# Expert stages of a five-block transformer kernel: two sets of dump places and two counters for scattered results, first weights ahead of the rows, the tile table behind the last positions

## Chip, cores, metric

The kernel runs on one core of a Trainium2 chip. The metric is the device time of one execution in microseconds, as the median of several runs.

## What is computed

The input is x, 8 batches of 512 tokens of width 128, float32. Six residual steps follow one another, each on a layer norm of x:

```
x = x + 0.5 * proto_ffn(norm(x))        # 2 of 32 prototypes, rank 16
x = x + attn0(norm(x))                  # windowed, selected and compressed keys, 16 heads
x = x + 0.5 * proto_ffn(norm(x))
x = x + 0.5 * moe(norm(x))              # 8 experts, best 2 a token
x = x + attn1(norm(x))                  # latent attention, 8 heads
x = x + 0.5 * moe(norm(x))
```

The change is about `moe`, which comes twice with the same weights:

```
logits = einsum('btd,ed->bte', tokens, gate_w) + gate_b
weights, expert_ixs = top_k(logits, 2)
weights = softmax(weights, axis=1)
for e in range(8):
    h = relu(einsum('btd,fd->btf', tokens, w1[e]) + b1[e])     # 128 -> 512
    y = einsum('btf,df->btd', h, w2[e]) + b2[e]                # 512 -> 128
    results = results + gate_per_expert[..., e:e+1] * y
```

## The kernel before

**The order of the stages.** The light part runs the first three steps and the first gate, batch by batch in four lanes that overlap. Then comes the first expert stage, `moe(0)`, on all batches together, then the second attention together with the second gate, then the second expert stage, `moe(1)`, and last the addition of its results. Each engine's program is written out by hand, in order; the engines meet at semaphores.

**From tokens to tiles.** For each batch, `positions` (VectorE) counts the tokens per expert and works out where in the DRAM buffer `xrow[r]` each of its two copies belongs: expert e owns the rows from e*4096 on. `scatter` (GpSimd) then sends eight indirect transfers of 128 rows. A row is 129 numbers wide; the last one, column D, holds the place in `yrow` to which the result of that row goes. Beforehand `xrow` is filled with empty rows whose column D points at one tile of dump places behind the 8192 result rows. `tile_table` (VectorE) turns the counts of all batches into a table of NT = 23 tiles of TS = 512 rows: the expert and the first row of each. It stands behind the last batch's gate weights (`weights_of_two`). Tiles that no expert fills are read from a region of empty rows.

**The expert stage, one iteration a tile.** Tiles are numbered n = r*23 + j.

- SP: `load_tile` reads the tile's expert from the table, loads its split weights (`wt`, 1 MB) and biases (`bcol`), then the 512 rows (`xt`). There are TRING = 4 slots. The weights of tile n+4 wait until tile n's `yT` is done (L565), the rows until its `xTl` is. At the head of a stage SP first waits for the table and then for all input scatters.
- TensorE transposes the rows and runs three products per split matmul: `hidden(n, c)` for four chunks c of 128, with `down(n-1, c)` of the tile before between them. `turn_back(n-2)` follows chunk 1, and `turn_rows(n+1)` chunk 2.
- ScalarE: `rows_high` writes the rounded rows `xTh`, `hidden` the ReLU `hf` and half of the roundings `hh`, `result` the bias step `yT`.
- VectorE: `rows_low(n+1)` behind chunk 2 copies column D into `goal[n % 4]` (L1716) and writes the rest `xTl` (L1717). `hidden_split` writes `hl`. `result(n-2)` behind chunk 1 copies the turned result into `yt`, of two slots (L1736).
- GpSimd: for each tile, four indirect transfers of 128 rows of 512 bytes from `yt` to `yrow`, at the places in `goal` (L663).

**The waits on the results.** Every result transfer adds 16 to one semaphore, `y_out`. These wait for it:

```
pool.wait_ge(y_out, 16 * T * n)                  # GpSimd, before tile n: tile n-1 landed
dve.wait_ge(y_out, 16 * T * (n - TRING + 1))     # goal of tile n: tile n-4 landed
dve.wait_ge(y_out, 16 * T * (n - 1))             # yt of tile n: tile n-2 landed
```

All others wait for a whole stage: SP before it reads the results back, `attention_setup` and the second table.

Of the kernel before, what the change touches and what calls it, by code (L numbers as in the profile page):

```python
# [17 lines left out]
P = 128  # L18
# [46 lines left out]
WCOLS = 4 * F  # L65

RW = D + 1
NPLACE = 2 * NB * S
NRES = NPLACE + TS
TRING = 4  # L70
# [91 lines left out]
C_FOUR = C_BASE + E  # L162
NCONST = C_FOUR + 2 * NCMP
DELTA_W = 2 * TOPK
# [21 lines left out]
def constants():  # L186
# [33 lines left out]
    c[:, C_BASE:C_BASE + E] = CAP * np.arange(E)  # L220
    c[:, C_FOUR:C_FOUR + 2 * NCMP] = np.tile(np.eye(2 * NCMP), (CT, 1))
    return c

# [10 lines left out]
def build(nc, dram, out):  # L234
    with ExitStack() as ctx:
# [40 lines left out]
        full = sb("full", [P, E, CAP // TS])  # L276
        jump = sb("jump", [P, E])
        after, hop = sb("after", [P, NT, E]), sb("hop", [P, NT, E])
        place = sb("place", [P, NB * 2 + 1, T], U32)
        tabf, tab = sb("tabf", [P, 2, NT]), sb("tab", [P, 2 * NT], I32)  # L280
# [107 lines left out]
        with ExitStack() as scope:  # L388
            mlane, glane = Lane("m_", bank=SIDE), Lane("g_", bank=SIDE)
            glane.gate_parts("g_")  # L390
            glane.xn_again = sb("g_xn_again", [P, T, RW])[:]
            PT = sb("PT", [P, 2, HQ, S])
            ks, cqs = sb("ks", [KS, 2, H1, S], F32R), sb("cqs", [KS, 2, 3, S], F32R)
            inv0, off, onum = sb("inv0", [P, S]), sb("off", [P, S]), sb("onum", [P, S])
            oT = sb("oT", [P, NQ, S])
            cqT, cqR = sb("cqT", [3 * DC, S]), sb("cqR", [3 * DC, S], F32R)
            kT, kR = sb("kT", [P, 2, S]), sb("kR", [KS, S], F32R)
            ckt = sb("ckt", [P, 2, T, DC])
            nm = sb("nm", [P, 2, NQ, T, HQ])
            gy = sb("gy", [P, 2, 2, T, D])  # L400

        with ExitStack() as scope:
# [37 lines left out]
            sem("pTs_psum"), sem("pTs_ready"))  # L440
        comb_psum, comb_ready, o_psum, bo_ready = (sem("comb_psum"), sem("comb_ready"), sem("o_psum"),
                                                   sem("bo_ready"))

# [9 lines left out]
        mh_psum, hf_ready, hh_ready, hl_ready = sem("mh_psum"), sem("hf_ready"), sem("hh_ready"), sem("hl_ready")  # L453
        my_psum, yT_ready, yt_psum, yt_ready, y_out = (sem("my_psum"), sem("yT_ready"), sem("yt_psum"),
                                                       sem("yt_ready"), sem("y_out"))
        gathered = [sem(f"gathered{k}") for k in range(4)]

        combined, bO_ready = sem("combined"), sem("bO_ready")
        cq_psum, cq_ready, cqT_ready, kr_psum, kr_ready, ckt_psum, ckt_ready = (
# [20 lines left out]

        G_LG, G_PM, G_MX, G_TOT, G_RANK, G_NUM = 0, T * E, T * E + P, T * E + P + 2, T * E + P + 4, 2 * T * E + P + 4

        def run(make, n_items, delta, steps, before=None):
# [44 lines left out]
        def _(sp):  # L528
# [30 lines left out]

            def load_tile(r, j):  # L560
                n = r * NT + j
                e = sp.value_load(tab[0:1, j:j + 1], min_val=0, max_val=E - 1)
                if n >= TRING:
                    sp.wait_ge(my_psum, n - TRING + 1)
                    sp.wait_ge(yT_ready, n - TRING + 1)  # L565
                sp.dma_start(wt[:, n % TRING, :].bitcast(F32),
                             wsplit[bass.ds(e, 1)].rearrange("e p c -> p (e c)").bitcast(F32)).then_inc(tile_in[n % TRING], 16)
                sp.dma_start(bcol[:, n % TRING, :],
                             dram["bcol"][bass.ds(e, 1)].rearrange("e p c -> p (e c)")).then_inc(tile_in[n % TRING], 16)
                at = sp.value_load(tab[0:1, NT + j:NT + j + 1], min_val=0, max_val=DUMP)  # L570
                if n >= TRING:
                    sp.wait_ge(xTl_ready, n - TRING + 1)
                sp.dma_start(flat(xt[:, n % TRING]),
                             xrow[r][bass.ds(at, TS), :].rearrange("(p t) d -> p (t d)", t=T)).then_inc(tile_in[n % TRING], 16)

            for r in range(2):
                sp.wait_ge(table_ready, r + 1)
                for k in range(NL):
                    done = [b for b in range(NB) if b % NL == k]
                    sp.wait_ge(scattered[k], 128 * len(done) * (r + 1))  # L580
                for j in range(NT):
                    load_tile(r, j)
                sp.wait_ge(y_out, 16 * T * NT * (r + 1))
                if r == 0:
                    for b in range(NB):
                        if b >= 2:
                            sp.wait_ge(combined, 3 * (b - 1))
                        load_results(sp, b, gy[:, b % 2], gathered[b % 2])
# [10 lines left out]
        def _(pool):  # L599
# [37 lines left out]
            def light_lane(b):  # L637
                for _ in range(NSA_AT + 1):
                    yield
                pool.wait_ge(norm["n_"].xn_ready, T * (b + 1))  # L640
                nc.gpsimd.tensor_tensor(x[:, b], x[:, b], over_tiles(row("bo"), D), ALU.add).then_inc(bo_ready, 1)
                yield
# [12 lines left out]
            def moe(r):  # L655
                for j in range(NT):
                    n = r * NT + j
                    pool.wait_ge(yt_ready, n + 1)

                    if n > 0:  # L660
                        pool.wait_ge(y_out, 16 * T * n)
                    for t in range(T):
                        nc.gpsimd.indirect_dma_start(  # L663
                            out=yrow,
                            out_offset=bass.IndirectOffsetOnAxis(ap=goal[:, n % TRING, t:t + 1], axis=0),
                            in_=yt[:, n % 2, t, :], in_offset=None).then_inc(y_out, 16)

# [3 lines left out]
            def side(b):  # L671
# [11 lines left out]
                pool.wait_ge(norm["m_"].xn_ready, T * (b + 1))  # L683
                nc.gpsimd.tensor_tensor(x[:, b], x[:, b], over_tiles(bOb[:], D), ALU.add).then_inc(bO_ready, 1)
                yield from idle(14 - 5)
# [657 lines left out]
        def _(dve):  # L1343
# [182 lines left out]
            def nsa(lane, b):  # L1526
# [73 lines left out]
                dve.wait_ge(o_psum, b + 1)  # L1600
                dve.wait_ge(bo_ready, b + 1)
                xb = flat(x[:, b])
# [31 lines left out]
            def positions(lane, n):  # L1634
# [9 lines left out]
                nc.vector.tensor_copy(pos[:, b, :], flat(lane.posf[:])).then_inc(pos_ready, 1)  # L1644
                nc.vector.tensor_scalar(lane.nm1[:], o[:, G_MX:G_MX + 2], -1.0, None, ALU.mult).then_inc(nm1_ready, 1)

            def weights_of_two(lane, n):
# [23 lines left out]
            def tile_table(r):  # L1671

                dve.wait_ge(pos_ready, NB * (r + 1))
                dve.wait_ge(gk_ready, NB * (r + 1))
                nt = CAP // TS
# [3 lines left out]
                link(nc.vector.tensor_reduce(ntile[:], full[:], X, ALU.add))  # L1679
                nc.vector.tensor_copy(last[:, 0:1], ntile[:, 0:1])  # L1680
                link(nc.vector.tensor_scalar(jump[:], ntile[:], float(-TS), float(CAP), ALU.mult, ALU.add))
                for e in range(1, E):
                    link(nc.vector.tensor_tensor(last[:, e:e + 1], last[:, e - 1:e], ntile[:, e:e + 1], ALU.add))
                link(nc.vector.memset(jump[:, E - 1:E], BIG))
                link(nc.vector.tensor_tensor(after[:], const[:, C_TILE:C_TILE + NT].unsqueeze(2).to_broadcast([P, NT, E]),
# [6 lines left out]
                if r > 0:  # L1692

                    dve.wait_ge(y_out, 16 * T * NT)
                nc.vector.tensor_copy(tab[:], flat(tabf[:])).then_inc(table_ready, 1)
# [14 lines left out]
            def moe(r):  # L1710
                def rows_low(n):
                    dve.wait_ge(xTh_ready, n + 1)

                    if n >= TRING:
                        dve.wait_ge(y_out, 16 * T * (n - TRING + 1))
                    nc.vector.tensor_copy(goal[:, n % TRING, :], xt[:, n % TRING, :, D].bitcast(U32))  # L1716
                    nc.vector.tensor_tensor(xTl[:, n % 2, :], ps[:, 0, :], xTh[:, n % 2, :].bitcast(F32),  # L1717
# [14 lines left out]
                def result(n):  # L1732
                    dve.wait_ge(yt_psum, n + 1)
                    if n >= 2:
                        dve.wait_ge(y_out, 16 * T * (n - 1))
                    nc.vector.tensor_copy(flat(yt[:, n % 2]), ps[:, 6 + n % 2, :]).then_inc(yt_ready, 1)  # L1736
# [22 lines left out]
            def attention_setup():  # L1759
                dve.wait_ge(y_out, 16 * T * NT)  # L1760
                nc.vector.memset(cqs[KMAX:KS].bitcast(F32), 1.0)
# [35 lines left out]
            def side(b):  # L1797
# [27 lines left out]
                dve.wait_ge(mo_psum, b + 1)  # L1825
                dve.wait_ge(bO_ready, b + 1)
                xb = flat(x[:, b])
# [36 lines left out]
            run(light_lane, NB, LIGHT_DELTA, LIGHT_STEPS, before)  # L1864
            tile_table(0)
            moe(0)
            attention_setup()
            run_attention(main, side)
            tile_table(1)
            moe(1)  # L1870
# [7 lines left out]
def lay_out(i):  # L1878
# [34 lines left out]
    place = [token + k * NB * S + b * S for b in range(NB) for k in range(2)]  # L1913
    place.append(NPLACE + np.arange(P)[:, None] * T + np.arange(T)[None])
    return {
# [39 lines left out]
```

## Time and profile before

| | |
|---|---|
| median of 3 runs | 1658.82 us (1653.46 to 1662.57) |
| the profiled execution | 1656.0 us, span 1654.2 us |
| TensorE busy | 1251.0 us, 76% |
| VectorE busy | 976.1 us, 59% |
| ScalarE busy | 654.6 us, 40% |
| GpSimd busy | 452.1 us, 27% |
| mean granted TensorE clock | 0.866 |
| first expert stage | about 642 to 843 us |
| second expert stage | about 1430 to 1628 us |

In the profile, PE is TensorE, PEld its weight load, DVE VectorE, ACT ScalarE, POOL GpSimd and SPq the queue that SP issues from. An engine's busy share is a mean over stages of different kinds; what sets the pace of one stage is read from the waits and the instructions of that stage. The line of each result scatter shows only its issue, and the transfer lands later.

### The profile page before, as it was taken

The numbers are of one execution on the slowest core, as the hardware profiler recorded it, in microseconds if no ns is written. First come the engines' busy times: TensorE is split into PE (matmuls) and PEld (weight loads), VectorE is DVE, ScalarE is ACT, GpSimd is POOL, SyncE is SP. The second block draws the span as 40 slices with busy tenths as digits, with TensorE's granted clock in tenths as the row PEclk, the third lists the DMA queues.
The fourth block names the chain that finished last, engine by engine and source line by source line (L and its number), as shares of the span: only waits on it lengthen the run. The fifth ranks groups of instructions, "written<-read, shape, count | busy, mean of one in ns | idle before, by whom it ended". The sixth has DMA issues, their size and how long they took to land.

```text
span 1654.2 us, 20320 instructions
## 1 busy us (share of the span) xinstructions
PE 1251.0 (76%) x6546; PEld 811.7 (49%) x6546; DVE 976.1 (59%) x3210; ACT 654.6 (40%) x1473; POOL 452.1 (27%) x520
## 2 busy tenths in 40 slices
PE   4778787887888754888827978888888796488880
PEld 2556565665666543666603333333333343366660
DVE  3666867767666443666627566657556563366654
ACT  1232332422323213666603544444445443366660
POOL 1133022010220221444543124132242012144551
PEclk9768897988989766999958989989989897699995
DMA  9843920000000004555310000000000000455535
GB/s 331 294 136 127 370 73 14 1 14 1 14 14 1 14 13 160 200 196 192 131 54 13 13 14 13 21 19 13 1 13 14 1 14 13 157 201 198 192 133 166
DMA packets 79369, 147.07 MB, mean 89 GB/s; under 512 B 15616, under 2 KB 41120, under 8 KB 73248
## 3 DMA queue, kind: packets, MB, share of 16 engines
q1 hardware_dynamic: 69280, 125.25, 22.2%
q0 software_dynamic: 9984, 20.53, 3.6%
q8 instruction: 52, 0.85, 0.2%
q14 instruction: 53, 0.43, 0.1%
HBM read 80.41 MB, written 65.34 MB: 88 GB/s over the span
## 4 chain that ended last, share of the span: by engine, by line
PE 57%; DVE 23%; issue 7%; ACT 5%; DMA 4%; POOL 3%; SPq 1%; POOLq 0%; DVEq 0%; ACTq 0%
PE ps L702 51%; PE ps L705 6%; DVE nm L1851 3%; POOL yrow L663 2%; DMA yrow<-yt,goal 2%; ACT light_arena L1182 1%; DVE light_stats L1392 1%; DVE light_arena L1415 1%; DVE light_arena L1453 1%; POOL xrow L632 1%; DVE ks L1859 1%; ACT light_arena L1145 1%; DVE light_arena L1417 1%; DMA gz<-yrow 1%; DVE oT L1795 1%
## 5 line engine op out<-in xcount | busy, mean ns | idle before, releaser
L1851 DVE TENSOR_REDUCE nm<-ps 128x1 f32<-128x512 f32 x256 | 172.4, 687 | 176.0 <-PE ps L702 175.2
L663 POOL DMA_INDIRECT yrow<-yt,goal x184 | 181.0, 984 | 235.0 <-DMA yrow<-yt,goal 125.0
L1324 ACT ACTIVATE PT<-ps 128x512 f32<-128x512 f32 x256 | 147.8, 595 | 222.1 <-PE ps L702 221.6
L1729 DVE TENSOR_TENSOR hl<-hf,hh 128x512 fp32r<-128x512 f32 x184 | 129.1, 701 | 107.2 <-ACT hh L1241 104.1
L1234 ACT ACTIVATE hf<-ps,bcol 128x512 f32<-128x512 f32 x184 | 126.7, 688 | 119.7 <-PE ps L702 68.7
L702 PE MATMUL ps<-xTh,wt 128*128 128x512 f32 x368 | 131.0, 438 | 49.8 <-issue 46.7
L702 PE MATMUL ps<-ks,cqs 102*128 102x512 f32 x256 | 127.3, 503 | 9.2 <-DVE ks L1859 8.4
L702 PE MATMUL ps<-cqs,ks 102*128 102x512 f32 x256 | 119.3, 473 | 7.4 <-ACT cqs L1335 4.1
L702 PE MATMUL ps<-hh,wt 128*128 128x512 f32 x368 | 117.9, 402 | 0.0
L702 PEld LDWEIGHTS ps<-ks,cqs 102*128 102x128 f32 x256 | 51.8, 202 | 97.3 <-issue 67.9
L702 PEld LDWEIGHTS ps<-pA,light_arena 128*128 128x128 f32 x512 | 78.8, 223 | 41.0 <-issue 30.8
L702 PEld LDWEIGHTS ps<-xTh,wt 128*128 128x128 f32 x368 | 62.4, 199 | 73.9 <-issue 60.6
L1145 ACT COPY light_arena<-ps 128x512 f32<-128x512 f32 x64 | 37.1, 580 | 151.3 <-PE ps L705 151.3
L702 PE MATMUL ps<-pB,light_xnT 128*128 128x512 f32 x128 | 84.3, 747 | 6.3 <-ACT light_arena L1145 6.3
L702 PE MATMUL ps<-PT,ckt 128*32 128x512 f32 x512 | 79.0, 691 | 13.1 <-DVE oT L1795 13.1
L705 PE MATMUL ps<-const,light_arena 128*128 128x128 f32 (+1 forms) x368 | 63.5, 299 | 31.6 <-DVE light_arena L1477 19.8
L702 PE MATMUL ps<-pA,light_arena 128*128 128x128 f32 x512 | 80.6, 309 | 8.1 <-ACT light_arena L1145 8.1
L702 PE MATMUL ps<-PT,const 128*32 128x512 f32 x512 | 82.5, 719 | 0.0
L1424 DVE TENSOR_TENSOR light_arena<-ps,light_arena 128x512 f32<-128x512 f32 x64 | 44.0, 688 | 58.8 <-PE ps L702 58.4
L702 PEld LDWEIGHTS ps<-hh,wt 128*128 128x128 f32 x368 | 70.4, 192 | 16.6
L702 PE MATMUL ps<-xTl,wt 128*128 128x512 f32 x184 | 74.9, 407 | 0.0
L702 PE MATMUL ps<-hl,wt 128*128 128x512 f32 x184 | 74.5, 405 | 0.0
(324 smaller groups left out, 2489.5 us busy)
## 6 DMA issues: line engine op xcount, KB each, us to landing
wt<-wsplit SPq DMA_DIRECT2D x46, 1024.0 KB, 4.9
xrow<-empty SPq DMA_DIRECT2D x2, 16770.0 KB, 50.6
xt<-xrow SPq DMA_DIRECT2D x46, 258.0 KB, 4.6
wsplit<-split SPq DMA_DIRECT2D x16, 512.0 KB, 2.9
stage<-in_w_dram SPq DMA_DIRECT2D x16, 256.0 KB, 3.6
gy<-yrow SPq DMA_DIRECT2D x16, 256.0 KB, 3.3
gz<-yrow SPq DMA_DIRECT2D x16, 256.0 KB, 4.9
yrow<-yt,goal POOLq DMA_INDIRECT x184, 3.6
```

Source lines behind the costliest of these rows:

```text
L632: nc.gpsimd.indirect_dma_start(out=xrow[r], out_offset=bass.IndirectOffsetOnAxis(ap=pos[:, b, 2 * t + k:2 * t + k + 1], axis=0), in_=rows_ ...
L663: nc.gpsimd.indirect_dma_start(out=yrow, out_offset=bass.IndirectOffsetOnAxis(ap=goal[:, n % TRING, t:t + 1], axis=0), in_=yt[:, n % 2, t, ...
L702: return pe.matmul(o, lhsT, rhs, start=start, stop=stop)
L705: return pe.transpose(o, in_, const[0:in_.shape[0], C_ID:C_ID + in_.shape[0]])
L1145: nc.scalar.copy(flat(lane.hwT[:, t % 2]), ps[:, lane.A, :]).then_inc(hwT_ready[r], 1)
L1182: e = nc.scalar.activation(probs0[:, a:a + n], probs0[:, a:a + n], ACT.Exp, bias=lane.nm0[:, i:i + 1], accum_out=lane.sum0[:, i:i + 1])
L1234: nc.scalar.activation(hf[:, k % 2, :], ps[:, 1 + k % 3, :], ACT.Relu, bias=bcol[:, n % TRING, c:c + 1]).then_inc(hf_ready, 1)
L1324: nc.scalar.activation(PT[:, k % 2, t, :], ps[:, RING_BANKS[tile_n[1, n] % RING], :], ACT.Exp).then_inc(p_ready, 1)
L1392: i = nc.vector.bn_stats(lane.stats[:, t, :], src[:, t, :])
L1424: nc.vector.tensor_tensor(lane.hw[:, t % 2].rearrange("p (n j) -> p n j", j=RANK), ps[:, lane.A, :].rearrange("p (n j) -> p n j", j=RANK), ...
L1729: nc.vector.tensor_tensor(hl[:, n % 2, c, :], hf[:, k % 2, :], hh[:, n % 2, c, :].bitcast(F32), ALU.subtract).then_inc(hl_ready, 1)
L1851: nc.vector.tensor_reduce(nm[:, a, h // HQ, t, h % HQ:h % HQ + 1], ps[:, RING_BANKS[tile_n[0, n] % RING], :], X, ALU.max, negate=True).the ...
```

## The change

Four things are changed together.

- **Result places and counters.** The dump places are now two tiles, for odd and even tiles. Empty rows carry the number `NOWHERE` = 2^20 in column D, and `goal` is the minimum of column D and the dump place of the tile's parity. `y_out` becomes two semaphores, one a parity. GpSimd waits before tile n for tile n-2, no longer for tile n-1. `goal` and `yt` wait for the same tiles as before.
- **First weights.** `load_tile` is split into `load_weights` and `load_rows`. The weights of a stage's first two tiles are issued ahead of the wait for the input scatters; in the first stage only those of lane 0 are waited for, whose buffers the weights overwrite. For this the buffers of the second gate are moved in SBUF, to lie behind the others.
- **Table.** `tile_table(r)` is called from `positions` of the last batch, ahead of `weights_of_two`, and doesn't wait for the gate weights. The running sum over the experts, seven adds one after another, is a product with a triangle of ones and a reduction.
- **Names.** `bo_ready` and `bO_ready` are one counter, `bias_ready`.

```
 NPLACE = 2 * NB * S
-NRES = NPLACE + TS
+NRES = NPLACE + 2 * TS
+NOWHERE = 2 ** 20
...
+        def results_out(n):
+
+            return 16 * T * (n // 2 + 1)
...
             for r in range(2):
                 sp.wait_ge(table_ready, r + 1)
+                def all_scattered(k):
+                    sp.wait_ge(scattered[k], 128 * len(range(k, NB, NL)) * (r + 1))
+
+
+                if r == 0:
+                    all_scattered(0)
+                for j in range(2):
+                    load_weights(r, j)
                 for k in range(NL):
-                    done = [b for b in range(NB) if b % NL == k]
-                    sp.wait_ge(scattered[k], 128 * len(done) * (r + 1))
+                    all_scattered(k)
                 for j in range(NT):
-                    load_tile(r, j)
-                sp.wait_ge(y_out, 16 * T * NT * (r + 1))
+                    if j >= 2:
+                        load_weights(r, j)
+                    load_rows(r, j)
+                for n in ((r + 1) * NT - 1, (r + 1) * NT - 2):
+                    sp.wait_ge(y_out[n % 2], results_out(n))
...
-                    if n > 0:
-                        pool.wait_ge(y_out, 16 * T * n)
+                    if n >= 2:
+                        pool.wait_ge(y_out[n % 2], results_out(n - 2))
                     for t in range(T):
                         nc.gpsimd.indirect_dma_start(
                             out=yrow,
                             out_offset=bass.IndirectOffsetOnAxis(ap=goal[:, n % TRING, t:t + 1], axis=0),
-                            in_=yt[:, n % 2, t, :], in_offset=None).then_inc(y_out, 16)
+                            in_=yt[:, n % 2, t, :], in_offset=None).then_inc(y_out[n % 2], 16)
...
                 nc.vector.tensor_scalar(lane.nm1[:], o[:, G_MX:G_MX + 2], -1.0, None, ALU.mult).then_inc(nm1_ready, 1)
+                if b == NB - 1:
+                    tile_table(r)
...
                 dve.wait_ge(pos_ready, NB * (r + 1))
-                dve.wait_ge(gk_ready, NB * (r + 1))
...
-                nc.vector.tensor_copy(last[:, 0:1], ntile[:, 0:1])
-                link(nc.vector.tensor_scalar(jump[:], ntile[:], float(-TS), float(CAP), ALU.mult, ALU.add))
-                for e in range(1, E):
-                    link(nc.vector.tensor_tensor(last[:, e:e + 1], last[:, e - 1:e], ntile[:, e:e + 1], ALU.add))
-                link(nc.vector.memset(jump[:, E - 1:E], BIG))
+                nc.vector.tensor_scalar(jump[:], ntile[:], float(-TS), float(CAP), ALU.mult, ALU.add)
+                link(nc.vector.tensor_tensor(upto_e[:], ntile[:].unsqueeze(1).to_broadcast([P, E, E]),
+                                             const[:, C_TRI:C_TRI + E * E].rearrange("p (a b) -> p a b", a=E), ALU.mult))
+                nc.vector.memset(jump[:, E - 1:E], BIG)
+                link(nc.vector.tensor_reduce(last[:], upto_e[:], X, ALU.add))
...
                     if n >= TRING:
-                        dve.wait_ge(y_out, 16 * T * (n - TRING + 1))
-                    nc.vector.tensor_copy(goal[:, n % TRING, :], xt[:, n % TRING, :, D].bitcast(U32))
+                        dve.wait_ge(y_out[n % 2], results_out(n - TRING))
+                    nc.vector.tensor_tensor(goal[:, n % TRING, :], xt[:, n % TRING, :, D].bitcast(U32),
+                                            place[:, 2 * NB + 1 + n % 2, :], ALU.min)
...
                     if n >= 2:
-                        dve.wait_ge(y_out, 16 * T * (n - 1))
+                        dve.wait_ge(y_out[n % 2], results_out(n - 2))
                     nc.vector.tensor_copy(flat(yt[:, n % 2]), ps[:, 6 + n % 2, :]).then_inc(yt_ready, 1)
...
     place = [token + k * NB * S + b * S for b in range(NB) for k in range(2)]
-    place.append(NPLACE + np.arange(P)[:, None] * T + np.arange(T)[None])
+    place.append(np.full((P, T), NOWHERE))
+    for odd in range(2):
+        place.append(NPLACE + odd * TS + np.arange(P)[:, None] * T + np.arange(T)[None])
```

## Rows read from the trace of the kernel before

**Rows 1.** Waits, 642 to 842 us: who waited for whom, us, times, longest.

```profile
POOL yrow L663 <- DMA yrow<-yt,goal: 64.6, 21, 5.0
...
DVE goal L1716 <- DMA yrow<-yt,goal: 13.2, 14, 2.1
```

**Rows 2.** Waits, 1430 to 1627 us.

```profile
POOL yrow L663 <- DMA yrow<-yt,goal: 60.4, 19, 4.7
```

**Rows 3.** Timeline, first stage, tile 4's start: start, us, what [idle before].

```profile
665.16 0.34 SPq L566 DMA_DIRECT2D wt<-wsplit  x1
...
666.68 0.97 POOL L663 DMA_INDIRECT yrow<-yt,goal  x1 [0.30 <-issue]
...
671.95 0.17 DVE L1716 COPY goal<-xt 128x4 uint32<-128x4 uint32 x1 [1.12 <-DMA yrow<-yt,goal]
...
672.82 0.70 PE L702 MATMUL ps<-xTh,wt 128*128 128x512 f32 x2 [1.54 <-issue]
```

**Rows 4.** Timeline, second stage, its tile 4's start.

```profile
1451.24 0.34 SPq L566 DMA_DIRECT2D wt<-wsplit  x1
...
1452.75 0.97 POOL L663 DMA_INDIRECT yrow<-yt,goal  x1 [0.30 <-issue]
...
1457.46 0.17 DVE L1716 COPY goal<-xt 128x4 uint32<-128x4 uint32 x1 [0.54 <-DMA yrow<-yt,goal]
...
1458.33 0.70 PE L702 MATMUL ps<-xTh,wt 128*128 128x512 f32 x2 [0.98 <-issue]
```

**Rows 5.** Timeline: tile 22's start and the reading back, both stages.

```profile
816.20 0.71 PE L702 MATMUL ps<-xTh,wt 128*128 128x512 f32 x2 [0.34 <-issue]
...
842.73 12.18 SPq L512 DMA_DIRECT2D gy<-yrow  x6
...
1602.81 0.70 PE L702 MATMUL ps<-xTh,wt 128*128 128x512 f32 x2 [0.34 <-issue]
...
1627.80 6.56 SPq L512 DMA_DIRECT2D gz<-yrow  x8
```

**Rows 6.** Timeline, first stage, starts of tiles 8 and 9.

```profile
706.53 0.97 POOL L663 DMA_INDIRECT yrow<-yt,goal  x1 [3.92 <-DMA yrow<-yt,goal]
...
706.74 0.70 PE L702 MATMUL ps<-xTh,wt 128*128 128x512 f32 x2 [2.00 <-issue]
...
710.34 0.97 POOL L663 DMA_INDIRECT yrow<-yt,goal  x1 [0.30 <-issue]
...
713.78 0.70 PE L702 MATMUL ps<-xTh,wt 128*128 128x512 f32 x2 [0.34 <-issue]
...
714.37 0.34 SPq L566 DMA_DIRECT2D wt<-wsplit  x1
...
717.94 0.68 DVE L1736 COPY yt<-ps 128x512 f32<-128x512 f32 x1
```

**Rows 7.** Chain that ended last, second stage, one result.

```profile
1599.94 0.69 DVE yt L1736
...
1601.00 0.96 POOL yrow L663
```

**Rows 8.** Result scatters of 640 to 850 us, from issue to landing.

```profile
DMA to landing us min/median/max: 2.2/3.6/5.8
```

**Rows 9.** Chain that ended last, entry of the first stage.

```profile
631.56 2.48 DMA xrow<-light_arena,pos
...
635.09 0.37 SPq L566
...
637.20 3.93 DMA xt<-xrow
```

**Rows 10.** Timeline, VectorE's table before the first stage: first, adds, last.

```profile
623.63 0.17 DVE L1676 TENSOR_TENSOR need<-count,const 128x8 f32<-128x8 f32 x1
...
624.76 1.32 DVE L1683 TENSOR_TENSOR last<-last,ntile 128x1 f32<-128x1 f32 x7
...
628.05 0.19 DVE L1695 CAST tab<-tabf 128x46 int32<-128x46 f32 x1
```

More of the change, by code:

```diff
@@ L162 @@
 C_FOUR = C_BASE + E
-NCONST = C_FOUR + 2 * NCMP
+C_TRI = C_FOUR + 2 * NCMP
+NCONST = C_TRI + E * E
 DELTA_W = 2 * TOPK
@@ L221, in constants @@
     c[:, C_FOUR:C_FOUR + 2 * NCMP] = np.tile(np.eye(2 * NCMP), (CT, 1))
+    c[:, C_TRI:C_TRI + E * E] = np.tri(E).reshape(-1)
     return c
@@ L276, in build @@
         full = sb("full", [P, E, CAP // TS])
-        jump = sb("jump", [P, E])
+        jump, upto_e = sb("jump", [P, E]), sb("upto_e", [P, E, E])
         after, hop = sb("after", [P, NT, E]), sb("hop", [P, NT, E])
-        place = sb("place", [P, NB * 2 + 1, T], U32)
+        place = sb("place", [P, NB * 2 + 3, T], U32)
         tabf, tab = sb("tabf", [P, 2, NT]), sb("tab", [P, 2 * NT], I32)
@@ L388, in build @@
         with ExitStack() as scope:
[L389 to L392, printed above, removed]
             ks, cqs = sb("ks", [KS, 2, H1, S], F32R), sb("cqs", [KS, 2, 3, S], F32R)
@@ L400, in build @@
             gy = sb("gy", [P, 2, 2, T, D])
+            PT = sb("PT", [P, 2, HQ, S])
+            mlane, glane = Lane("m_", bank=SIDE), Lane("g_", bank=SIDE)
+            glane.gate_parts("g_")
+            glane.xn_again = sb("g_xn_again", [P, T, RW])[:]
         with ExitStack() as scope:
@@ L440, in build @@
             sem("pTs_psum"), sem("pTs_ready"))
-        comb_psum, comb_ready, o_psum, bo_ready = (sem("comb_psum"), sem("comb_ready"), sem("o_psum"),
-                                                   sem("bo_ready"))
+        comb_psum, comb_ready, o_psum, bias_ready = (sem("comb_psum"), sem("comb_ready"), sem("o_psum"),
+                                                   sem("bias_ready"))
         lg_psum, pm_ready, pm_psum, dg_ready, nm1_ready = (sem("lg_psum"), sem("pm_ready"), sem("pm_psum"),
@@ L453, in build @@
         mh_psum, hf_ready, hh_ready, hl_ready = sem("mh_psum"), sem("hf_ready"), sem("hh_ready"), sem("hl_ready")
-        my_psum, yT_ready, yt_psum, yt_ready, y_out = (sem("my_psum"), sem("yT_ready"), sem("yt_psum"),
-                                                       sem("yt_ready"), sem("y_out"))
+        my_psum, yT_ready, yt_psum, yt_ready = sem("my_psum"), sem("yT_ready"), sem("yt_psum"), sem("yt_ready")
+        y_out = [sem(f"y_out{odd}") for odd in range(2)]
         gathered = [sem(f"gathered{k}") for k in range(4)]
-        combined, bO_ready = sem("combined"), sem("bO_ready")
+        combined = sem("combined")
         cq_psum, cq_ready, cqT_ready, kr_psum, kr_ready, ckt_psum, ckt_ready = (
@@ L558, in _, with load_weights @@
             sp.wait_ge(split_out, 32 * E)
-            def load_tile(r, j):
+            def load_weights(r, j):
                 n = r * NT + j
@@ L569, in load_tile, with load_rows @@
                              dram["bcol"][bass.ds(e, 1)].rearrange("e p c -> p (e c)")).then_inc(tile_in[n % TRING], 16)
+            def load_rows(r, j):
+                n = r * NT + j
                 at = sp.value_load(tab[0:1, NT + j:NT + j + 1], min_val=0, max_val=DUMP)
@@ L640, in light_lane @@
                 pool.wait_ge(norm["n_"].xn_ready, T * (b + 1))
-                nc.gpsimd.tensor_tensor(x[:, b], x[:, b], over_tiles(row("bo"), D), ALU.add).then_inc(bo_ready, 1)
+                nc.gpsimd.tensor_tensor(x[:, b], x[:, b], over_tiles(row("bo"), D), ALU.add).then_inc(bias_ready, 1)
                 yield
@@ L683, in side @@
                 pool.wait_ge(norm["m_"].xn_ready, T * (b + 1))
-                nc.gpsimd.tensor_tensor(x[:, b], x[:, b], over_tiles(bOb[:], D), ALU.add).then_inc(bO_ready, 1)
+                nc.gpsimd.tensor_tensor(x[:, b], x[:, b], over_tiles(bOb[:], D), ALU.add).then_inc(bias_ready, 1)
                 yield from idle(14 - 5)
@@ L1600, in nsa @@
                 dve.wait_ge(o_psum, b + 1)
-                dve.wait_ge(bo_ready, b + 1)
+                dve.wait_ge(bias_ready, b + 1)
                 xb = flat(x[:, b])
@@ L1692, in tile_table @@
                 if r > 0:
-                    dve.wait_ge(y_out, 16 * T * NT)
+                    for n in (NT - 1, NT - 2):
+                        dve.wait_ge(y_out[n % 2], results_out(n))
                 nc.vector.tensor_copy(tab[:], flat(tabf[:])).then_inc(table_ready, 1)
@@ L1759, in attention_setup @@
             def attention_setup():
-                dve.wait_ge(y_out, 16 * T * NT)
+                for n in (NT - 1, NT - 2):
+                    dve.wait_ge(y_out[n % 2], results_out(n))
                 nc.vector.memset(cqs[KMAX:KS].bitcast(F32), 1.0)
@@ L1825, in side @@
                 dve.wait_ge(mo_psum, b + 1)
-                dve.wait_ge(bO_ready, b + 1)
+                dve.wait_ge(bias_ready, NB + b + 1)
                 xb = flat(x[:, b])
@@ L1864, in _ @@
             run(light_lane, NB, LIGHT_DELTA, LIGHT_STEPS, before)
-            tile_table(0)
             moe(0)
@@ L1868, in _ @@
             run_attention(main, side)
-            tile_table(1)
             moe(1)
```

## The prediction

> **What bounds the kernel now.** I read the chain that ended last first, then the waits of each expert stage, then single tiles in the timeline. The two expert stages (about 642 to 843 us and 1430 to 1628 us) are where the change acts. Each handles 23 tiles of 512 rows. The waits of the first stage show GpSimd idle 64.6 us for its own result scatters, in 21 of its 22 intervals, and VectorE's `goal` copy waiting 13.2 us in 14 tiles for the same transfers; GpSimd in the second stage waits 60.4 us [rows 1, 2]. I call "start" of a tile the moment TensorE begins its first hidden matmul. From tile 4 to tile 22 the starts lie at 672.82 and 816.20 us, and at 1458.33 and 1602.81 us [rows 3 to 5]: 143.4 and 144.5 us for 18 tiles, 8.0 us a tile.
>
> TensorE does not need that. A tile that waits for nothing but its own rows runs from 706.74 to 713.78 us, 7.04 us [rows 6]. GpSimd's share is smaller: four scatters issued 1.27 us apart, so the fourth begins 3.81 us after the first (706.53 to 710.34), 5.1 us a tile [rows 6]. What is added is serial: it then waits until that fourth scatter has landed. A late scatter reaches TensorE by `goal`: tile n may overwrite the ring slot only when tile n-4 has landed, and VectorE computes xTl behind that copy. Tile 4 shows it: tile 0's fourth scatter begins at 666.68, `goal` is released at 671.95 (5.27 us later) and TensorE starts at 672.82, 0.87 us after `goal` [rows 3]. So start(n) = fourth scatter(n-4) + landing + 0.87, where landing is counted to the `goal` copy.
>
> **The change part by part.**
>
> *Two counters, two sets of dump places.* GpSimd's wait for the tile just before goes; it waits for the tile two before, which began a whole tile earlier. A tile's scatters then follow as soon as its result is copied. Result copy to first scatter is 1.06 us when GpSimd is free (1599.94 to 1601.00) [rows 7]. The result of tile n-4 is copied in iteration n-2, 4.16 us after start (713.78 to 717.94) [rows 6]. So the fourth scatter(n-4) begins at start(n-2) + 4.16 + 1.06 + 3.81 = start(n-2) + 9.03. That leaves the `goal` wait, which the change keeps at the same distance of four tiles. With P the mean period, 2P = 9.03 + landing + 0.87.
>
> The landing is the one disputed price. It depends on the 1 MB weight load that SP issues in the same period: here 0.59 us after a start (713.78 to 714.37) [rows 6]. It follows the bias step of the tile before, which needs only that tile's last TensorE work, so it stands at 7.04 + 0.59 = 7.6 us after the start before, whether or not the next start is held. The freed scatter would therefore always begin about 9.03 - 7.6 = 1.4 us behind a weight load. Tile 0 of the first stage has just this phase, load at 665.16 and fourth scatter at 666.68 (1.52 us), landing 5.27 us [rows 3]. Tile 0 of the second stage has it too, 1451.24 and 1452.75: `goal` at 1457.46, 4.71 us [rows 4]. Their mean is 4.99. So 2P = 9.03 + 4.99 + 0.87 = 14.89, P = 7.44: VectorE's `goal` takes over from GpSimd as the limit, not TensorE. From both sides: over the first stage the landings run from 2.2 to 5.8 us with a median of 3.6 [rows 8]; with 2.2 or 3.6 the formula gives 6.0 or 6.7, and TensorE's 7.04 binds; with 5.8 it gives P = 7.85. I take 7.44, by the rows with the same phase.
>
> The Trainium skill (DMA: Bandwidth & Descriptors, "Anatomy of one DMA — SWDGE (gpsimd) path") puts a GpSimd transfer at about 2.0 us plus its bytes over 436 GB/s, most of it the write's receipt; for 64 KB that is an estimate of 2.15 us. The shortest landings here, 2.2 us, agree, those beside a weight load do not [rows 3, 8]. By that rule alone TensorE would bind, the second case below.
>
> Tiles 0 to 3 have no such wait, and tile 4 already depends on tile 0, whose scatters do not move. Seventeen tiles (5 to 21) come at P; tile 22 comes behind a period with no weight load and takes 7.04. So each stage's 18 tiles become 17 x 7.44 + 7.04 = 133.5 us: 9.9 and 11.0 us less.
>
> *Tail.* Now tile 22 starts at 816.20 and everything has landed at 842.73, 26.5 us; in the second stage 25.0 us [rows 5], because the last three results stand in GpSimd's line. After: tile 20's result starts scattering at start(22) + 5.2, tiles 21 and 22 follow at 5.1 us each, the fourth scatter of 22 begins at 5.2 + 10.2 + 3.8 = 19.2, and lands 2.2 later: 21.4. Gain 5.1 and 3.6 us. The reads of results behind it and the attention setup wait for both counters and are not otherwise changed.
>
> *First weights of each stage.* SP now loads the weights of tiles 0 and 1 as soon as the table is there. Today the last input scatter lands at 634.04 (631.56 + 2.48), then SP issues the weights at 635.09, and the rows only at 637.20 [rows 9]. Without the weights in front the rows go out where the weights do now, about 2.0 us sooner. The second entry has the same steps. Against it: two weight loads, 2 MB, now fly while the last scatters land. The table would be ready near 625.5, the loads out near 626.6 and 628.3, so the last scatter at 631.56 begins 3 us behind one. That may take its landing from 2.5 to between 3 and 5 us [rows 3, 9]. Net 1.0 us gained a stage, between -0.5 and +2.5.
>
> *Table behind the last positions.* The table runs 623.63 to 628.24 us [rows 10]. Behind the last positions it would begin about 621.8, before the gate weights and not after them. Seven dependent adds (1.32 us and a gap) become one product and one reduction; I put these at 0.5 us, two instructions of about the size of the table's last (0.19 us) and their gaps. It ends about 2.7 us sooner, hidden under the scatters until 634.04. Without the early weights it would be worth nothing. The gate weights come some 3.7 us later; nobody uses them before the stage is over.
>
> *At nothing.* `goal` as a minimum instead of a copy is the same 128x4 instruction on the same path (0.17 us) [rows 3]. The joined bias counter, the moved buffers and the added constant columns (64 floats a partition, in the first load) cost under 0.3 us. The one wait I see added, SP's and VectorE's second counter at each end, is already met when the last tile lands.
>
> **Sum.** 9.9 + 11.0 + 5.1 + 3.6 + 2 x 1.0 = 31.6 us, rounded to 31 for GpSimd's occasional slow scatter. The profiled execution took 1656.0 us (span 1654.2), so 1625.0; the median of the three runs, 1658.82, is 2.8 above it, so about 1628.
>
> **The rivals.**
>
> *TensorE binds (landing under 4.2 us).* The median landing of 3.6 speaks for it; the two rows of the same phase speak against. P = 7.04 saves another 17 x 0.40 x 2 = 13.6 us: about 1614. Chance 0.22.
>
> *Landings at the long end (5.8 us and more).* A shorter period packs the same bytes closer, and `goal` waits longer. P = 7.85 costs 17 x 0.41 x 2 = 14 us of the gain: about 1642; with the entry's gain gone too, 1645. Chance 0.18.
>
> *Nothing comes of it.* GpSimd's issue would have to be held while earlier scatters are in flight, so that the four-tile distance and the queue give the old 8.0. Against it: the last input scatters are issued back to back without it. The tails would then drain at the old pace too, and the entries' 2 us would be left: about 1657, within 0.5% (8.3 us, about what a measurement of this kernel can tell from no change). Chance 0.08.
>
> *Slower.* The same `goal` wait with a stretched landing: beyond P = 8.62, that is landings of 7.3 us, both stages together take 34 x 8.62 + 2 x 7.04 = 307.2 us where they take 287.9 now. That is 19.3 us more against 10.7 us from tails and entries, and the kernel is over 0.5% slower, 1667 or more. No scatter of the first stage took over 5.8 us. Chance 0.03.
>
> **How the numbers follow.** The forecast, P between 7.25 and 7.65, has 0.49 and the time 1621 to 1635. The range, 1610 to 1645, takes in the first two rivals and leaves out the last two and a margin. Faster by over 0.5% (under 1650.5): 0.49 + 0.22 + 0.18 = 0.89, less 0.01 for what overlaps the bound: 0.88. Same 0.08, slower 0.04.
>
> **What would show it.** GpSimd's waits for its own scatters fall from about 125 us to near none, and its idle time is put down to the result copy. `goal` waits for scatters in most tiles, more than 20 us over both stages. Weight load to fourth scatter is about 1.4 us apart, and landings near 5 us follow. Start 4 to start 22 is about 134 us. Start 22 to the last landing is 21 to 22 us in both stages. The first rows are issued about 635 us, after two weight loads at 626 to 629. Wrong would be a `goal` without waits (TensorE binds) or periods of 8 us with GpSimd's issues stretched.

## Result and profile after

Over 11 runs each, the changed kernel takes 1635.03 us in the median (1624.42 to 1639.41), the one before 1653.46 us (1642.66 to 1662.57). The ratio is 0.987, with a 95% interval of 0.9845 to 0.9894: 1.3% faster, some 21 us. The time lies at the upper edge of the forecast (1621 to 1635 us) and inside the range (1610 to 1645). Part of that is luck: the forecast took 31 us off a median that had come from three runs and was 5 us higher. Off the later median the same 31 us would give 1622, 13 us under the measured time; the forecast gain is half as much again as the 21 us measured.

The profiled executions are 25.1 us apart: spans of 1654.2 and 1629.1 us. Of this 24.8 us lie between the last input scatter and the reading back of the results, in the two stages.

| stretch, first / second stage, us | before | after | forecast gain | gain |
|---|---|---|---|---|
| last input scatter to tile 4's start | 41.26 / 39.90 | 39.72 / 39.49 | 2.0 | 2.0 |
| tile 4's start to tile 22's | 143.38 / 144.48 | 135.33 / 137.97 | 20.9 | 14.6 |
| tile 22's start to the reading back | 26.53 / 24.99 | 21.61 / 21.58 | 8.7 | 8.3 |

The waits of the changed kernel's first stage (640 to 840 us) answer to [rows 1]. GpSimd (L685) now waits for the result copy, and for its own transfers 0.9 us where it was 64.6. The `goal` (L1740) still waits, 8.4 us in 11 tiles, and 9.1 us in 10 tiles of the second stage.

```profile
POOL yrow L685 <- DVE yt L1761: 80.3, 21, 28.9
...
DVE goal L1740 <- DMA yrow<-yt,goal: 8.4, 11, 1.3
...
POOL yrow L685 <- DMA yrow<-yt,goal: 0.9, 3, 0.3
```

The timeline of the changed kernel around the starts of tiles 10 to 12 shows where the period now comes from. It answers to [rows 3, 6].

```profile
720.68 0.71 PE L724 MATMUL ps<-xTh,wt 128*128 128x512 f32 x2 [1.02 <-issue]
...
724.84 0.68 DVE L1761 COPY yt<-ps 128x512 f32<-128x512 f32 x1
...
725.80 0.97 POOL L685 DMA_INDIRECT yrow<-yt,goal  x1 [2.78 <-DVE yt L1761]
...
728.05 0.71 PE L724 MATMUL ps<-xTh,wt 128*128 128x512 f32 x2 [0.68 <-issue]
...
728.30 0.33 SPq L575 DMA_DIRECT2D wt<-wsplit  x1
...
729.62 0.97 POOL L685 DMA_INDIRECT yrow<-yt,goal  x1 [0.30 <-issue]
...
735.51 0.16 DVE L1740 TENSOR_TENSOR goal<-xt,place 128x4 uint32<-128x4 uint32 x1 [1.18 <-DMA yrow<-yt,goal]
...
736.37 0.70 PE L724 MATMUL ps<-xTh,wt 128*128 128x512 f32 x2 [1.61 <-issue]
```

Tile 8's result is copied 4.16 us after tile 10's start, its scatters begin 0.96 us later, and the fourth begins at 729.62, 8.94 us after the start (9.03 was worked out). That is 1.32 us behind a weight load. Tile 12's `goal` is released 5.89 us later, and TensorE starts 0.86 us after it. Every step of the forecast chain is there, and the landing is the one that is longer than forecast (4.99).

The chain that ended last, at the entry of the changed kernel's first stage, answers to [rows 9].

```profile
634.99 4.98 DMA xrow<-light_arena,pos
...
640.78 2.59 DMA xt<-xrow
...
643.41 1.13 PE ps L727 x4
```

The last input scatter takes 4.98 us to land, where it took 2.48. The rows are therefore issued 5.79 us after it began, no sooner than before (5.64 us). The gain is in the row load, 2.59 us where it was 3.93 with a weight load in front of it.

### The profile page after: what moved, and what is told of

It reads as the page before. It is cut to its first block, busy times and chain, and to the rows that moved or that the text cites. A ratio compares the mean times of both kernels' runs of the same rounds, so it can differ in the third digit from the quotient of the medians.

```text
span 1629.1 us, 20308 instructions
## 1 busy us (share of the span) xinstructions
PE 1247.5 (77%) x6546; PEld 809.8 (50%) x6546; DVE 970.6 (60%) x3198; ACT 655.1 (40%) x1473; POOL 455.4 (28%) x520
## 4 chain that ended last, share of the span: by engine, by line
PE 59%; DVE 23%; issue 6%; ACT 5%; POOL 3%; DMA 3%; SPq 1%; POOLq 0%; DVEq 0%; ACTq 0%
PE ps L724 53%; PE ps L727 7%; DVE nm L1877 3%; POOL yrow L685 2%; ACT light_arena L1204 1%; DVE light_stats L1414 1%; DVE light_arena L1437 1%; DVE light_arena L1475 1%; DVE light_arena L1439 1%; POOL xrow L654 1%; ACT light_arena L1167 1%; DVE ks L1885 1%; DVE oT L1821 1%; DVE onum L1819 1%; DVE off L1818 1%
## 5 line engine op out<-in xcount | busy, mean ns | idle before, releaser
L685 POOL DMA_INDIRECT yrow<-yt,goal x184 | 184.5, 1003 | 206.7 <-DVE yt L1761 163.4
```

Source lines behind the costliest of these rows:

```text
L685: nc.gpsimd.indirect_dma_start(out=yrow, out_offset=bass.IndirectOffsetOnAxis(ap=goal[:, n % TRING, t:t + 1], axis=0), in_=yt[:, n % 2, t, ...
```

## Experiments

Each was timed in turns with the kernel before on the same chip. "One run" is a single time with a profile, which has no interval. The first two columns behind the ratio are tile 4's start to tile 22's and tile 22's start to the reading back; the last is the last input scatter's start to TensorE's first transpose. All in us, first / second stage.

| kernel | ratio (95%) or time | starts 4 to 22 | tail | entry |
|---|---|---|---|---|
| before | 1 | 143.38 / 144.48 | 26.53 / 24.99 | 9.62 / 9.19 |
| after | 0.987 (0.985 to 0.989) | 135.33 / 137.97 | 21.61 / 21.58 | 8.42 / 8.36 |
| counters only | 0.983 (0.979 to 0.988) | 134.49 / 136.97 | 21.64 / 21.60 | 9.45 / 9.28 |
| old GpSimd wait | 1.000 (0.997 to 1.004) | 142.40 / 143.88 | 25.05 / 26.26 | 8.34 / 8.03 |
| 8 goal slots | 0.971 (0.966 to 0.976) | 126.77 / 126.74 | 21.61 / 21.58 | 8.17 / 8.35 |
| weights later | 0.969 (0.964 to 0.974) | 126.84 / 126.87 | 21.66 / 21.59 | 8.54 / 7.96 |
| goal waits for n-3 | 1993.0, one run | 300.36 / 300.28 | 23.23 / 23.40 | 8.67 / 8.49 |
| 8 slots, one tile early | 1612.4, one run | 126.75 / 126.77 | 21.62 / 21.60 | 7.24 / 6.34 |
| 8 slots, old GpSimd wait | 1649.9, one run | 139.74 / 137.81 | 32.95 / 31.77 | 8.55 / 8.10 |
| all three | 0.967 (0.964 to 0.971) | 126.72 / 126.76 | 21.61 / 21.58 | 6.68 / 6.19 |

### One part alone: the counters

The kernel before with this part of the change, the `goal` as a minimum and the two dump tiles as in the full diff:

```
-                    if n > 0:
-                        pool.wait_ge(y_out, 16 * T * n)
+                    if n >= 2:
+                        pool.wait_ge(y_out[n % 2], results_out(n - 2))
```

> The kernel before with one part of the change: two dump tiles, two result counters, the goal as a minimum (and the joined bias counter, which makes room for the second). No early weights, old table. Theory (nearly all of the gain is GpSimd's lifted wait): tile 4 to tile 22 in about 134 to 138 us in both stages, the tail 21.6 us, the entry as before (41.3 and 39.9 us from the last input scatter to tile 4's start); ratio to the kernel before 0.987 to 0.989. Rival (the early weights carry a good part): ratio above 0.992.

Ratio 0.983: the whole gain of the change, since the two intervals overlap (0.979 to 0.988 here, 0.985 to 0.989 there). That is a little more than was expected (0.987 to 0.989). The two stretches are those of the changed kernel to within 1.0 us. The entry is the old one: 9.45 and 9.28 us to the first transpose.

### One part undone: GpSimd's wait

```
-                    if n >= 2:
-                        pool.wait_ge(y_out[n % 2], results_out(n - 2))
+                    if n >= 1:
+                        pool.wait_ge(y_out[(n - 1) % 2], results_out(n - 1))
```

> The changed kernel with GpSimd waiting for the tile just before again, all else as changed (two dump tiles, early weights, early table). Theory: tile 4 to tile 22 back at 143 to 145 us, tail at 25 to 26.5 us, only the entries' 0.4 to 1.5 us a stage left; ratio to the kernel before 0.998 to 1.000. Rival (the entries or the table give more than their stretch shows): ratio 0.995 or below.

Ratio 1.000. Early weights and early table are worth nothing that 12 runs can tell. In the entry they show 1.3 and 1.2 us. The early table was not tried by itself.

### Eight goal slots

The scatter reads its places from the same larger ring.

```
-            goal = sb("goal", [P, TRING, T], U32)
+            goal = sb("goal", [P, 2 * TRING, T], U32)
...
-                    if n >= TRING:
-                        dve.wait_ge(y_out[n % 2], results_out(n - TRING))
+                    if n >= 2 * TRING:
+                        dve.wait_ge(y_out[n % 2], results_out(n - 2 * TRING))
```

> The changed kernel with eight goal slots in place of four, so that the goal of tile n waits for tile n-8 and never holds VectorE. Theory (goal's wait for landings of about 5 us sets the period of 7.55 to 7.7 us now): no wait of the goal on scatters, tile 4 to tile 22 in 127 us in both stages, 8 to 11 us less each, ratio to the kernel before about 0.976 (1614 us). Rival (another wait takes its place, the yt slots, the landed rows or a lower TensorE clock): 134 us or more, ratio 0.985 or above.

The `goal` never waits on a scatter, and both stages run at 7.04 us a tile, TensorE's own pace, to 0.1 us over 18 tiles: 8.6 and 11.2 us less than in the changed kernel. A fall of TensorE's clock, one of the rivals, didn't come: the granted clock is 1.00 in the middle of both stages (650 to 797 and 1409 to 1556 us). These are two starts one tile apart in this kernel's timeline; only about 0.35 us of idle time for xTl is left in each.

```profile
670.59 0.69 PE L724 MATMUL ps<-xTh,wt 128*128 128x512 f32 x2 [0.35 <-issue]
...
677.61 0.69 PE L724 MATMUL ps<-xTh,wt 128*128 128x512 f32 x2 [0.33 <-issue]
```

Sixteen bytes a partition and slot, 64 in all, are worth more than the change itself gave: 0.971 against 0.987, where 0.976 was expected.

### Weight loads behind the fourth scatter

```
                     sp.wait_ge(yT_ready, n - TRING + 1)
+                if j >= TRING:
+                    sp.wait_ge(hf_ready, FC * (n - 2) + 2)
```

> The changed kernel with four goal slots as it has them, but the weight load of tile n also waits until the second hidden chunk of tile n-2 has been through ScalarE, which puts it about 3.3 us behind a tile's start instead of 0.6, behind the fourth scatter (2.0 us) instead of 1.4 us ahead of it. Theory (the landing is long because the fourth scatter falls 1.4 us behind a weight load): landing to the goal 3 to 4 us, goal waits few, tile 4 to tile 22 in 127 to 130 us, ratio 0.976 to 0.981. Rival (the landing is long for itself, with more scatters in flight): landings stay near 5 us, 135 to 138 us, ratio 0.987. Third: the weights come too late for TensorE, and it waits for them: slower than the changed kernel.

With the four slots left as they were, the same 7.04 us a tile; the ratio is 0.969, better than the 0.976 to 0.981 expected. In this kernel's timeline the weights now go out 1.17 us behind the fourth scatter, and the next `goal` finds its slot free:

```profile
673.22 0.97 POOL L687 DMA_INDIRECT yrow<-yt,goal  x1 [0.30 <-issue]
...
674.39 0.33 SPq L577 DMA_DIRECT2D wt<-wsplit  x1
...
677.30 0.15 DVE L1742 TENSOR_TENSOR goal<-xt,place 128x4 uint32<-128x4 uint32 x1
```

So the landing is under 4.08 us (673.22 to 677.30), against 4.6 to 6.3 us where `goal` waited in the changed kernel's first stage. It is much shorter than that bound. By the semaphore events of the traces, this scatter lands in 2.24 us, and the fourth scatters of tiles 0 to 17 of both stages in 2.23 to 2.5 us, but for two (2.77 and 3.11). In the kernel with eight slots, which runs at the same 7.04 us a tile and has its fourth scatters 1.5 us behind a weight load, the same scatters take 4.3 to 6.0 us. The two kernels have the same pace and the same waits of GpSimd; they differ in the phase of the weight load (and in slots that hold nothing up in either). So the rival, more scatters in flight, falls: the phase to the weight load made the landing long.

### The goal one tile tighter

```
-                        dve.wait_ge(y_out[n % 2], results_out(n - TRING))
+                        dve.wait_ge(y_out[(n - 3) % 2], results_out(n - 3))
```

> The changed kernel with the goal of tile n waiting for tile n-3 in place of n-4: the same wait one tile tighter. Theory (start(n) = fourth scatter(n-3) + landing + 0.87, the fourth scatter at start(n-1) + 9.0, landing 5): the period goes to 9.0 + 5.0 + 0.87 = 14.9 us, or a little more where TensorE's granted clock falls in the longer waits, so tile 4 to tile 22 takes 265 to 285 us and the kernel 1880 to 1920 us. Rival (the goal copy is only where the wait is booked, and does not set the pace): well under 200 us for the 18 tiles.

The 18 tiles take 300.4 and 300.3 us, 16.7 us a tile in the mean, and the kernel 1993.0 us: more than the 265 to 285 and the 1880 to 1920 expected. The timeline shows the formula hold and one term of it move:

```profile
764.02 1.19 PE L724 MATMUL ps<-xTh,wt 128*128 128x512 f32 x2 [7.93 <-issue]
...
775.08 0.97 POOL L685 DMA_INDIRECT yrow<-yt,goal  x1 [0.30 <-issue]
780.34 0.16 DVE L1740 TENSOR_TENSOR goal<-xt,place 128x4 uint32<-128x4 uint32 x1 [7.67 <-DMA yrow<-yt,goal]
...
781.20 1.19 PE L724 MATMUL ps<-xTh,wt 128*128 128x512 f32 x2 [8.11 <-issue]
```

The landing, counted to the `goal`, is 5.26 us and the step behind it 0.86, close to what was expected. The fourth scatter comes 11.06 us after the start, not 9.0: after an idle time of 8 us TensorE's first pair of matmuls takes 1.19 us and not 0.70, and the mean granted clock of 700 to 900 us is 0.70. The result copy comes 6.0 us after a start in this kernel's held tiles, and 4.16 us in the changed kernel. The expectation undersized what the clock costs. That `goal`'s wait sets the pace where it binds is shown all the same.

### Old GpSimd wait with eight slots

The edit of the second experiment on top of eight slots.

> The changed kernel with eight goal slots, and GpSimd waiting for the tile just before as in the kernel before: only its own chain of issue and landing is left to set the pace. Theory (GpSimd's chain of 3.9 us of issue plus landing plus 0.7 was the limit before, and goal only passed it on): TensorE's starts are held by the yt slots instead, GpSimd's first scatters come 7.5 to 8 us apart, tile 4 to tile 22 in 138 to 143 us. Rival (the goal wait alone was the limit, in both kernels): 127 us, as with eight slots and the new wait.

139.74 and 137.81 us, at the low end of the 138 to 143 expected. The result copy into the `yt` slots now waits 52.6 us for scatters, in 21 tiles, and TensorE runs ahead of GpSimd, which shows as a tail of 33 and 32 us. From the last input scatter to the reading back the stages take 211.7 and 208.1 us, as in the kernel before (211.2 and 209.4). So GpSimd's serial chain alone set the old pace; `goal` only passed it on to TensorE.

### One tile's weights early

On top of eight slots:

```
-                for j in range(2):
+                for j in range(1):
                     load_weights(r, j)
...
-                    if j >= 2:
+                    if j >= 1:
                         load_weights(r, j)
```

> The changed kernel with eight goal slots and the weights of only one tile, not two, ahead of the wait for the input scatters. Theory (the last input scatter lands in 5.0 us and not 2.3 to 2.5 because it begins 3.2 us behind the second weight load): its landing falls to 2.3 to 3 us, and from its issue to TensorE's first transpose it takes 5.8 to 6.6 us, where two early tiles took 8.2 to 8.4; 3 to 4 us less in both entries together. Rival (the scatter lands late because of the first load, or for its own sake): landing 4 to 5 us, 8 us or more.

The last input scatter lands in 3.26 and 2.46 us (both 5.0 in the changed kernel), and the entries are 7.24 and 6.34 us. Together 2.9 us less than with eight slots alone, just short of the 3 to 4 expected; the first entry missed its bounds (landing 2.3 to 3 us, entry 5.8 to 6.6).

```profile
631.85 3.26 DMA xrow<-light_arena,pos
...
636.33 2.71 DMA xt<-xrow
```

### All three

Eight slots, later weights, one tile early.

> The changed kernel with eight goal slots, the weight loads moved behind the fourth scatter, and one tile's weights early: the version that should be the fastest. Theory: 126.8 us for tile 4 to tile 22 (TensorE's own 7.04 a tile, which neither of the first two can shorten further), entries about 2 us shorter each than with two early tiles; ratio to the kernel before 0.966 to 0.970, some 3 us under either of the two alone. Rival (the second tile's weights now come late and hold TensorE at tile 1): the entries give nothing, ratio 0.969 to 0.972.

Ratio 0.967, median 1601.3 us, the fastest here. Its stages take 185.43 and 184.75 us from last input scatter to reading back, where eight slots alone take 186.97 and 187.10. The entries are 1.5 and 2.2 us shorter than with eight slots alone, about the 2 us expected, and TensorE is not held at tile 1. The 3.9 us are seen in the profile; the intervals of the two ratios overlap and don't show it.

## Why the prediction was right, and what was off

**Counters and dump places.** Right in mechanism and place. GpSimd's wait was the old limit (undone, the gain is gone; alone, it is all there). `goal` took over, not TensorE: the rival "TensorE binds" fell, and it is what eight slots or later weights make true. The rival "landings at the long end" (5.8 us) fell too, if by less: single landings reach 6.3 us, their mean does not. One sign was off: `goal` waits in 21 tiles, about every other one, 17.5 us in all, and not in most tiles and over 20 us. A tile that its wait holds back is followed by one that takes 7.04 us, so the formula for two periods holds all the same.

**The landing, and with it the period: the step that was mis-sized.** The landing was put at 4.99 us, which gave P = 7.44. In the 21 tiles whose `goal` waited in the changed kernel (11 and 10), its release came 5.2 us after the fourth scatter began, in the mean of either stage, from 4.56 to 6.34. With that the formula gives (9.03 + 5.2 + 0.87) / 2 = 7.55. The first stage has 7.55 for the 17 tiles ((135.33 - 7.05) / 17), the second 7.70. Most of the rest of the second stage's excess sits in one place, its timeline around tile 6:

```profile
1452.01 1.49 POOL L685 DMA_INDIRECT yrow<-yt,goal  x1 [0.31 <-issue]
1453.81 0.97 POOL L685 DMA_INDIRECT yrow<-yt,goal  x1 [0.30 <-issue]
...
1460.04 0.16 DVE L1740 TENSOR_TENSOR goal<-xt,place 128x4 uint32<-128x4 uint32 x1 [2.22 <-DMA yrow<-yt,goal]
...
1460.91 1.19 PE L724 MATMUL ps<-xTh,wt 128*128 128x512 f32 x2 [2.67 <-issue]
...
1469.49 0.70 PE L724 MATMUL ps<-xTh,wt 128*128 128x512 f32 x2 [0.35 <-issue]
```

A slow scatter (1.49 us, where the next takes 0.97), a landing of 6.23 us, 2.67 us idle, then matmuls at the lower clock level (1.19 us a pair, granted clock 0.80 over the tile), and a tile of 8.58 us with no wait in front of the next. Landings are uneven: a long one costs in full, and a short one gives nothing back below 7.04 us. By the semaphore events of the trace, the 36 fourth scatters of tiles 0 to 17 land in 5.0 us in the mean. So the two rows gave the mean landing well, and what they missed is that the waits which set the pace are for the longer ones. What the price of 4.99 left out is 0.11 us a tile over 34 tiles, 3.7 us, and 2.6 us more in the second stage (0.15 us over 17 tiles): the 6.3 us missing. Of the 2.6 us some 2.0 come from around tile 6, 0.5 from the slow scatter and 1.5 from the slow tile. Tile 21 is most of the rest: it was held there (7.82 us) and not in the first stage (7.04).

**The landing without a load.** The Trainium skill (DMA: Bandwidth & Descriptors, "Anatomy of one DMA — SWDGE (gpsimd) path") puts a GpSimd transfer at about 2.0 us plus its bytes over 436 GB/s, an estimate of 2.15 us for 64 KB. The changed kernel's trace agrees where no weight load is near: the fourth scatters of tiles 18 to 22 land in 2.23 to 2.26 us. It does not agree behind one: those of tiles 0 to 17, which begin 1.3 to 1.8 us behind a load, land in 4.5 to 6.3 us. The Trainium skill says on the same page, in "Queues, rings and completion order", that each DMA engine takes turns between the queue rows it has work for, a packet at a time. That these turns are what makes the landing long is not shown, since no run looked at single packets.

**Tail.** Right: 21.61 and 21.58 us, 21.4 worked out. Most of it is three results in GpSimd's line at 5.1 us each.

**First weights.** The sum was right by luck (2.0 us for both stages, 1.5 and 0.4 to tile 4's start), its parts weren't. The rows do not go out 2.0 us sooner, because the landing took all of the upper bound of the cost named against it (5.0 us). What paid was the row load without weights in front, 2.59 us for 3.93, which the sum left out.

**Table.** From the last positions to the table it is 3.39 us (624.96 to 628.35), where it was 6.51 (621.54 to 628.05): 3.1 us sooner for 2.7 forecast.

**From profile to median.** The profiles are 25.1 us apart, the ratio says 21 and the two medians 18. The kernel before was profiled 2.5 us above its median, the changed one 4.2 us below. Single runs of either kernel spread over 15 to 20 us. Of the changed kernel's, the longer ones have the lower mean granted clock (1639.41 us at 0.861, 1624.42 at 0.872); what moves the clock from run to run was not tried.

## What to carry over

When a serial wait goes, look for the next buffer that the same transfer has to free, and work out its period from the distance in tiles: here it was a ring of 16-byte entries, and doubling it was worth more than the change. Price a transfer's landing at the phase it will have to the large loads, not at its median; moving the large load by some 3 us did as much as the larger ring. Issuing a load earlier is not free when something on the path is still landing.

## What the runs showed of the hardware

- An indirect scatter of 64 KB lands in 2.2 to 2.3 us with no weight load near (tiles 18 to 22 of the changed kernel and of the one with eight slots) and in 4.3 to 6.3 us when it begins 1.3 to 1.8 us behind a 1 MB weight load (tiles 0 to 17 of the same two). With the load moved to 1.17 us behind its start, and the load before it 5.9 us ahead, it is back at 2.2 to 2.5 us but for two of 36.
- The last input scatter took 4.5 to 5.1 us in the twelve entries that have two weight loads ahead of it, the second 3.2 to 3.6 us ahead. In the four with a single load, 5.4 to 5.7 us ahead, it took 2.42, 2.46, 2.73 and 3.26 us, and in the four with none 2.3 to 2.5 us.
- With no wait left on a landing the stages became regular: 126.72 to 126.87 us for 18 tiles in eight stages of four kernels, where the changed kernel has 135.33 and 137.97.
- TensorE's granted clock fell to a mean of 0.70 (700 to 900 us) in a stage where it idled 8 us of every 17; it was 1.00 in stages with 0.35 us of idle time before each tile's start. At the lower of the two levels (1.2 and 2.4 GHz) a pair of matmuls takes 1.19 us, at the higher 0.70.
